# Far keys for 24 more queries, maxima without a join, and new orders at both ends of an attention and expert kernel

## The diff under test

- For the upper keys of query block 3 (queries 96 to 127), the first 24 queries take the far keys and the last 8 the true ones, each with four matmuls of their own; six of the eight matmuls with the relative table fall away.
- DVE no longer joins the halves of the maxima. PE turns both, each as soon as it is complete, and `max_cut` reduces over twice the columns.
- The masks of the FFN's inner rows (`hidden_masks`) stand next to the expert masks in the loop, before the first turn of the attention output.
- At the start, DVE normalises the first rows before it cuts the weights; the maxima of batches 0 and 1 are loaded by SP, not ACT; zeroing of Z[1] goes from POOL to ACT, and the third norm from DVE to ACT; score and maxima chunks are interleaved otherwise.
- At the end, the cuts of OC, X2F and HF go from POOL to DVE and ACT, half of the last `load_m` goes to SP, the last gate and up projection of PE comes before `down` of the batch before it (which gets a PSUM bank of its own), and several orders change.

```diff
+FARQ = (P - RIGHT) % QR
 ...
         def down_bank(bt, t):
-            return (MX[0], BC)[t] if ends(bt) else BB
+            return (MX[0], BC)[t] if ends(bt) else MX[1] if bt.b == NB - 2 else BB
 ...
@@ sync: the two first batches, and the end
+            load_m(x0, range(4))
             write_keys(x2)
             write_flat(x2)
             write_queries(x2)
             load_keys(x2)
             load_z(x2)
+            load_m(x1, range(4))
             load_r(x2)
 ...
-            for i in range(NB - 1, NB + 1):
-                step_all(i // 2, i % 2)
+            load_xb(xl)
+            load_m(xl, (2, 3))
+            store(xd)
+            store(xp)
 ...
@@ tensor: chunk
+                split = FARQ if rt == 1 and lb == NFAR else 0
+                if split:
+                    groups = groups[split // 4:]
                 for g in range(NG):
+                    o = bank[:, P * g:P * g + P].rearrange("p (j l) -> p j l", j=4)
+                    moving = Z[bt.b % 3][:, :, g, QR * lb:QR * lb + QR]
+                    if split:
+                        mm(o[:, :, 0:split], K4[bt.b % 3][:, g, L:LK], moving[:, :, 0:split],
+                           start=g == 0, stop=False, skip_group_check=True)
                     keys_of = K4[bt.b % 3][:, g, L:LK] if far else K4[bt.b % 3][:, g, P * rt:P * rt + P]
-                    last = mm(bank[:, P * g:P * g + P], keys_of,
-                              Z[bt.b % 3][:, :, g, QR * lb:QR * lb + QR],
-                              start=g == 0, stop=g == NG - 1 and not groups, skip_group_check=True)
+                    last = mm(o[:, :, split:QR], keys_of, moving[:, :, split:QR],
+                              start=g == 0 and not split, stop=g == NG - 1 and not groups, skip_group_check=True)
@@ tensor: max_turn
-                pe.wait_ge(s_mxc, bt.count(1, 1))
 ...
-                nc.tensor.transpose(BA[:, 0:P], MXC[:, :], I32[:, :]).then_inc(s_mt_full, 1)
+                for rt in range(NT):
+                    pe.wait_ge(s_tr, bt.count(NCH, NCH - 1 + rt))
+                    last = nc.tensor.transpose(BA[:, P * rt:P * rt + P], MXR[:, rt, :], I32[:, :])
+                last.then_inc(s_mt_full, 1)
@@ tensor: the end
             x2_turn(xl)
+            h_turn(xp)
             logits(xl)
-            h_turn(xp)
             experts(xl)
-            down(xp)
             gate_up(xl, 0)
             gate_up(xl, 1)
-            for t in range(NT):
-                h_turn_last(t)
+            h_turn_last(0)
+            down(xp)
+            h_turn_last(1)
 ...
@@ scalar
-            load_m(x0)          # before the third batch's rows are copied
 ...
-            load_m(x1)          # after the last exponentials of batch 0
 ...
+            hidden_high(xd)     # new: ACT writes the high half of HF
 ...
@@ vector
-                v.tensor_tensor(MXC[:, :], MXR[:, 0, :], MXR[:, 1, :], ALU.max).then_inc(s_mxc, 1)
 ...
-                v.tensor_reduce(MN[:, :], BA[:, 0:P].rearrange("p (q l) -> p l q", q=4), axis=AX_X,
+                v.tensor_reduce(MN[:, :], BA[:, 0:NT * P].rearrange("p (q l) -> p l q", q=4 * NT), axis=AX_X,
                                 op=ALU.max).then_inc(s_m16, 1)
 ...
@@ vector: step_all
-                max_join(i0)
                 max_cut(i0)
                 max_scale(i0)
                 masks(m2)
+                hidden_masks(m2)
                 out_turn(m1, 0)
 ...
                 out_back(m1)
-                hidden_masks(m2)
                 maxima(i1, 0)
@@ vector: the start
-            far_bias()
-            cut_projections()
             norm1(x0)
             rows_first()
+            cut_projections()
+            far_bias()
@@ vector: the end
             out_back(xp)
+            attention(xp)       # was on POOL
 ...
             norm2(xp)
+            rows2(xp)           # was on POOL
 ...
-            hidden_mask(xp)
+            hidden_mask_first(xp)
             masks(xl)
             rows_mask(xl, 0)
+            hidden_mask_of(1)
             rows_mask(xl, 1)
-            hidden_masks(xl)
-            result(xp)
             gates_scale_last(0)
             hidden_last(0)
+            hidden_masks(xl)
             gates_scale_last(1)
             hidden_last(1)
-            for t in range(NT):
-                hidden_mask_last(t)
+            hidden_mask_last(0)
+            result(xp)
+            hidden_mask_last(1)
```

More of the change, by code:

```diff
@@ L418, in load_keys, with load_m, store @@
                              wide_k[bt.par].rearrange("(g x) r t -> (x r) g t", g=NG)).then_inc(s_kl[bt.par], 16)
+            def load_m(bt, heads):
+                sp.wait_ge(s_m16, bt.count(2, 2))
+                sp.wait_ge(s_z[bt.par], bt.half(64, 64))
+                for j in heads:
+                    row = 32 * j + 3
+                    sp.dma_start(Z[bt.b % 3][row:row + 1, j, :, :].rearrange("o g (b l) -> o (g b) l", l=QR),
+                                 M16[32 * j:32 * j + 32, :]).then_inc(s_m[bt.par], 16)
+            def store(bt):
+                sp.wait_ge(s_yf, bt.count(1, 1))
+                sp.dma_start(out[bass.ds(bt.b, 1), :, :].rearrange("o (t p) d -> p (o t) d", p=P),
+                             Y[bt.par][:, :, :]).then_inc(s_y[bt.par], 16)
             def load_z(bt):
                 if bt.b == 2:
-                    sp.wait_ge(s_zero, 2)
+                    sp.wait_ge(s_zero, 1)
                 sp.wait_ge(s_qfd[bt.par], bt.by(-2).half(32, 32))
@@ L467, in step_all @@
                 late = Batch(trip, u - 2)
[L468 to L472, removed]
+                if late.there():
+                    store(late)
             load_xf(x2)
@@ L477, in _ @@
             for bt in (x0, x1):
-                sp.wait_ge((s_qzero, s_zero)[bt.b], 1)
+                sp.wait_ge(s_qzero, (1, 3)[bt.b])
                 sp.wait_ge(s_qd, bt.count(2, 2))
@@ L707, in h_turn_last @@
                 if t == 0:
-                    pe.wait_ge(s_yf, xp.count(1, 1))
+                    pe.wait_ge(s_ht, xp.count(1, 1))
                 turn(h_bank(xl, t), lambda s, t: H16[:, s, t, :, :].rearrange("p a i -> p (a i)"), s_ht_full, (t,))
@@ L998, in _ @@
             score_chunk(x1, 4)
-            for n in range(2, 5):
-                max_chunk(x2, n)
-                score_chunk(x1, n + 3)
+            max_chunk(x2, 2)
+            score_chunk(x1, 5)
+            max_chunk(x2, 3)
+            score_chunk(x1, 6)
+            max_chunk(x2, 4)
             max_chunk(x2, 5)
+            score_chunk(x1, 7)
+            max_chunk(x2, 6)
+            max_chunk(x2, 7)
             score_chunk(x1, 8)
[L1004 to L1008, removed]
+            max_chunk(x2, 8)
             max_chunk(x2, 9)
             x2_turn(x0)
+            score_chunk(x1, 9)
             max_chunk(x2, 10)
+            max_chunk(x2, 11)
+            score_chunk(x1, 10)
+            logits(x0)
+            max_chunk(x2, 12)
+            score_chunk(x1, 11)
+            max_chunk(x2, 13)
             score_chunk(x1, 12)
-            max_chunk(x2, 11)
-            logits(x0)
+            max_chunk(x2, 14)
             score_chunk(x1, 13)
-            for n in range(12, 16):
-                max_chunk(x2, n)
+            max_chunk(x2, 15)
             run(pe, step_all)
@@ L1026, in _ @@
             gate_up(xd, 0)
+            score_chunk(xl, 0)
+            score_chunk(xl, 1)
             gate_up(xd, 1)
-            for n in range(0, 4):
-                score_chunk(xl, n)
+            score_chunk(xl, 2)
             project_out(xp)
-            for n in range(4, 9):
+            for n in range(3, 10):
                 score_chunk(xl, n)
             h_turn(xd)
-            for n in range(9, 12):
+            for n in range(10, 13):
                 score_chunk(xl, n)
             x2_turn(xp)
-            for n in range(12, 14):
-                score_chunk(xl, n)
+            score_chunk(xl, 13)
             logits(xp)
@@ L1124, in load_m @@
                 act.wait_ge(s_z[bt.par], bt.half(64, 64))
-                for j in range(4):
+                for j in range(2 if ends(bt) else 4):
                     row = 32 * j + 3
@@ L1265, in weight_sum, with hidden_high @@
                 copy(RP1[:, :], REX[:, :], ACT.Copy, scale=0.5, bias=0.5).then_inc(s_rex, 1)
+            def hidden_high(bt):
+                act.wait_ge(s_h, bt.count(2, 2))
+                act.wait_ge(s_ht_full, bt.by(-1).count(1, 1))
+                copy(H16[:, 0, :, :, :], HF[:, :, :].rearrange("p t (o i) -> p t o i", o=1).to_broadcast([P, NT, 2, NI]),
+                     ACT.Copy).then_inc(s_h16, 1)
             def gate_tanh_last(t):
@@ L1288, in _ @@
                  WARM[:, 0:2].bitcast(F32).to_broadcast([P, 4 * (L + 1)]), ACT.Copy).then_inc(s_qzero, 1)
+            copy(Z[1][:, :, :, :].rearrange("p j g l -> p (j g l)").bitcast(F32),
+                 WARM[:, 0:2].bitcast(F32).to_broadcast([P, 2 * NG * L]), ACT.Copy).then_inc(s_qzero, 1)
             act.wait_ge(s_cst, 32)
@@ L1339, in _ @@
```

(89 more changed lines are left out.)

11 lines of the change are left out of this document (2 added, 9 removed).

## The computation

```python
attn = einsum('bhld,bhrd->bhlr', q, k) * scale
dist = clip(arange(L)[None, :] - arange(L)[:, None], -LEFT, RIGHT) + LEFT   # LEFT 64, RIGHT 8
rel = einsum('bhld,lrd->bhlr', q, dist_emb[dist]) * scale
out = einsum('bhlr,bhrd->bhld', softmax(attn + rel), v)        # then @ Wo.T + bo, added to x
...
logits = layernorm(x) @ gate_w.T                               # 8 experts
sel, rw = argmax(logits), sigmoid(max(logits))
xs = layernorm(x) * (rw * (sel == e))                          # for each expert e
out = out + (xs @ w_up[e].T) * silu(xs @ w_gate[e].T) @ w_down[e].T
```

## Baseline

| | us |
|---|---|
| time, median of 3 runs | 456.19 (455.17 to 457.91) |
| the profiled execution's own time | 458.92 |
| its span in the profile | 457.1 |
| PE busy | 413.7 (90%) |
| DVE busy | 378.3 (83%) |
| ACT busy | 259.8 (57%) |
| POOL busy | 179.4 (39%) |

### One profiled run, no edit

The page is one execution under the profiler, slowest core; times in us unless marked ns, Lnnn a source line. Parts: engine busy times, 40 slices in busy tenths (PEclk is TensorE's granted clock), DMA queues, the critical chain, the costliest instruction groups (busy, mean ns, idle before and its releaser), DMA issues.

```text
span 457.1 us, 18876 instructions
## 1 busy us (share of the span) xinstructions
PE 413.7 (90%) x7875; PEld 357.7 (78%) x7875; DVE 378.3 (83%) x979; ACT 259.8 (57%) x547; POOL 179.4 (39%) x315
## 2 busy tenths in 40 slices
PE   4985969899999999999999999999999999997865
PEld 1775848688897979797979888897979797977734
DVE  6578745898998889898989898988989888995775
ACT  3633646567484848485847667484848483646211
POOL 6357623344261706171625344351706160405020
PEclk9899898999999999999999999999999999999968
DMA  7410481928476665839192849466675839010000
GB/s 228 139 24 3 139 180 40 240 39 247 85 220 112 199 130 166 167 121 207 42 255 71 226 73 253 78 211 121 184 146 160 159 122 198 4 25 3 11 4 24
DMA packets 84278, 57.78 MB, mean 126 GB/s; under 512 B 7776, under 2 KB 76256, under 8 KB 84064
## 3 DMA queue, kind: packets, MB, share of 16 engines
q1 hardware_dynamic: 81120, 56.43, 49.2%
q10 hardware_dynamic: 3072, 0.14, 0.5%
HBM read 31.31 MB, written 24.77 MB: 123 GB/s over the span
## 4 chain that ended last, share of the span: by engine, by line
PE 54%; DVE 29%; issue 6%; ACT 3%; DMA 3%; POOL 2%; ACTq 1%; SPq 0%; DVEq 0%; POOLq 0%
DVE MXR L1647 14%; PE MX L532 7%; PE SC L532 6%; PE MX L539 5%; PE PO L671 5%; PE SC L539 5%; PE BC L671 4%; DMA Z<-M 3%; PE BA L518 2%; PE BA L520 2%; PE BA L519 2%; PE BB L518 2%; DVE XM L1795 2%; PE BB L520 2%; PE BB L519 2%
## 5 line engine op out<-in xcount | busy, mean ns | idle before, releaser
L1647 DVE TRANSPOSE_TENSOR_REDUCE MXR<-MX 128x16 f32<-128x512 f32 x256 | 176.6, 703 | 28.4 <-PE MX L539 24.9
L1074 ACT ACTIVATE PT<-SC 128x512 f32<-128x512 f32 x248 | 142.1, 601 | 39.1 <-PE SC L539 36.0
L532 PE MATMUL MX<-Z,K 128*128 128x128 f16 x1056 | 103.5, 221 | 9.1 <-DVE MXR L1647 5.5
L532 PE MATMUL SC<-Z,K 128*128 128x128 f16 x992 | 97.0, 221 | 6.2 <-DMA Z<-M 3.5
L532 PEld LDWEIGHTS MX<-Z,K 128*128 128x128 f16 x1056 | 64.5, 98 | 17.5 <-DVE MXR L1647 16.4
L539 PE MATMUL MX<-R,TZ 128*128 128x64 f16 x1456 | 73.0, 192 | 0.0
L532 PEld LDWEIGHTS SC<-Z,K 128*128 128x128 f16 x992 | 62.0, 98 | 10.1 <-ACT PT L1074 6.1
L539 PE MATMUL SC<-R,TZ 128*128 128x64 f16 x1360 | 68.5, 193 | 0.0
L1983 POOL TENSOR_SCALAR OC<-OC 128x256 f16<-128x256 f32 x15 | 6.1, 408 | 148.8 <-DVE OC L1630 148.8
L539 PEld LDWEIGHTS MX<-R,TZ 128*128 128x128 f16 x1456 | 60.7, 98 | 0.0
L539 PEld LDWEIGHTS SC<-R,TZ 128*128 128x128 f16 x1360 | 56.9, 98 | 0.0
(11 more groups left out here) (274 smaller groups left out, 844.4 us busy)
## 6 DMA issues: line engine op xcount, KB each, us to landing
turned_q<-QA SPq DMA_DIRECT2D x28, 512.0 KB, 4.4
R<-turned_q SPq DMA_DIRECT2D x56, 256.0 KB, 5.6
K<-wide_k SPq DMA_DIRECT2D x14, 384.0 KB, 6.5
flat_q<-QK SPq DMA_DIRECT2D x28, 128.0 KB, 2.1
Z<-flat_q SPq DMA_DIRECT2D x56, 64.0 KB, 3.7
wide_k<-QK SPq DMA_DIRECT2D x14, 192.0 KB, 2.1
XF<-in_x SPq DMA_DIRECT2D x16, 128.0 KB, 6.2
XB<-in_x SPq DMA_DIRECT2D x16, 128.0 KB, 5.8
```

What stands on the lines that cost most here:

```text
L532: last = mm(bank[:, P * g:P * g + P], keys_of, Z[bt.b % 3][:, :, g, QR * lb:QR * lb + QR], start=g == 0, stop=g == NG - 1 and not groups, ...
L1074: copy(PT[:, rt, :, QR * lb:QR * lb + QR], score_bank(bt, n)[:, :].rearrange("p (h l) -> p h l", h=NH), ACT.Exp, scale=SCALE).then_inc(s_e ...
L1647: v.tensor_reduce(MXR[:, rt, :].rearrange("p (j g b) -> p g j b", j=4, b=8)[:, :, :, lb], MX[n % 2][:, :].rearrange("p (h l) -> p h l", l= ...
```

## On the chip

The edit saved 2.5% of the run time.

The kernel takes 444.99 us (median of 4 runs, 443.58 to 446.65) against 456.74 us of the kernel before beside it (4 runs, 455.17 to 457.91): 11.75 us less, a ratio of 0.9746 with a 95% interval of 0.970 to 0.9792.

The account below looks back on a forecast made before the run. It took the loop as bound by PE, 97% busy, with the chain passing through DVE where the maxima end. Loop 3.5, start 3 and end 3 made some 9.5 us, taken as 8.7 for overlapping waits: 447.5 us, range 442.5 to 453.0.

Parts of the forecast that it names:

- the start: Kernel start: maxima of batch 1 sent by SP some 3 us earlier, smaller pieces under 1 us; counted as 3 us.
- the loop: Loop steps: join and matmul savings, less PE's wait behind the masks, give 0.25 to 0.3 us for 13 steps, 3.5 us.
- the end: Kernel end: POOL's 1.38 us cut goes to DVE, the 1.28 us warm-up falls into a wait; with other cuts about 3 us.
- The first rows, the norm and ACT's queue: Kernel start: the edits to the first rows, the norm and ACT's queue together add under 1 us of gain.
- Sent by SP, the maxima of batch 1: Kernel start: sent by SP once they exist, these maxima land by the time PE needs them, some 3 us earlier.
- the forecast's case for the other side: Masks' wait costs the loop 6.5 us; SP's in-order queue delays batch 2's relative rows, eating the start's gain; about 460 us.
- Without the join PE goes on 0.35 us earlier: Loop, where the maxima end: dropping DVE's 0.30 us join lets PE go on about 0.35 us earlier.
- Six fewer matmuls: Loop, relative table: six matmuls fewer and four more with keys save some 0.08 us a chunk, 0.15 us a step.
- The early masks make PE wait: Loop, before the gate projection: masks moved forward make PE wait up to 0.5 us; the later maxima recover most of it.

## Review

### Why the prediction was right, and which steps of it were not

The forecast was 447.5 us, 8.7 us faster, with a range of 442.5 to 453.0; measured were 444.99 us, 11.75 us less than the 456.74 us beside it. The direction and the range held. Of its three terms the start was too small by half or more, the loop too large by more than half, and the end about right. The sum came out near because the two misses have opposite signs; that part is luck.

**The main cause.** More than half of the gain is the start: the cut of the maxima of batch 2, after which the loop's rhythm sets in, came 6.8 us earlier in the profiled executions, and about 9 us earlier where PE's granted clock between 58 and 73 us was alike (a mean of 0.89; 79.27 us with only the inner masks back at their old place in the loop, 88.38 us in the kernel before). The largest single piece shown there is that POOL no longer zeroes two buffers while DVE prepares the first rows and weights. Beside that zeroing of 3.55 us DVE's cast of the weights took 3.83 us, without it 0.42 us. With only the zeroing moved, the kernel before took 454.21 us, a ratio of 0.9947 (0.9926 to 0.9969), and its first queries were ready 3.4 us earlier. That is 2.4 us of the 11.75; the rest of the start is made of the smaller pieces below.

The Trainium skill says in "SBUF — State Buffer", section "SBUF: two separate sides", that VectorE and GpSimd take a shared pair of ports as "an **exclusive lock**, not a bandwidth split", with VectorE needing it in its two-port modes or, with two inputs in SBUF, against a GpSimd operation that reads SBUF. The traces agree: casts and scalings of the rows that started beside a zeroing ended 0.1 to 0.3 us after the end of one, while a subtraction with two SBUF inputs took 0.70 us beside the zeroing and away from it.

**The first rows, the norm and ACT's queue add under 1 us.** This step of the forecast failed, and is the large miss. The first queries alone came 3.3 us earlier. The forecast took the length of the cast of the weights, 3.83 us for 520 columns, as its cost; that a cast of 256 columns right behind it took 0.29 us, and that it lay beside POOL's zeroing of 3.55 us, was to be seen in the timelines. The order of rows and weights, which was the visible edit, was worth nothing by itself (445.64 us with it undone). Undoing the zeroing alone moved the queries by 0.8 us, since PE otherwise waits 2.1 us for a table that SP loads; undoing both moved them by 2.5 us. In the time the zeroing alone cost 2.2 us (447.15, in an interval that overlaps) and both 3.15 us (448.14, in an interval that just overlaps). From the queries to the first cut of the maxima a further 1.4 us were saved, 0.8 us of which were lost again with only the join put back. A second such hold, 1.19 us in place of 0.18 us for scaling the first maxima beside POOL's blocks, went as well, and with four DMAs issued by ACT ahead of its next copy the copy came 1.3 us later.

**Sent by SP, the maxima of batch 1 land 3 us earlier.** The first score chunk of batch 1 did start earlier: at 58.0 us where it was 62.5 us with these loads on ACT. But little of it arrived: PE then idled 2.94 us before the first maxima chunk of batch 2, and its granted clock was 0.50 for the next 6 us:

```profile
63.00:66.00 3.00, 2.78 (x25) 2.41 (x26) 0.72 (x1) 0.39 (x2) 0.00 (x0) 0.50 0.01 3
66.00:69.00 3.00, 3.00 (x39) 3.00 (x37) 2.19 (x6) 1.56 (x5) 2.12 (x2) 0.50 0.02 5
```

The columns are PE, PEld, DVE, ACT and POOL busy, then the granted clock, the DMA share and GB/s; 0.50 is the lower of PE's two levels, 1.2 GHz. The loads by SP are not what brought this: the kernel before idles 3.18 us in front of that first score chunk and has a clock of 0.55 from 69 to 72 us. With the loads on ACT again and the same mean clock (0.77 from 58 to 73 us), the cut of batch 2 came 1.1 us later: that, and not 3 us, is what the landmarks show for this step. With SP's two loads swapped the idle was 2.54 us, ahead of the score chunk, and the time 444.87 us. That SP's queue would give part of the gain back was the forecast's case for the other side. It happened in form, for PE's idle stands ahead of the maxima of batch 2 in place of the score chunk of batch 1, and is about as long as with the loads on ACT (2.94 against 2.98 us).

**Without the join PE goes on 0.35 us earlier in each step.** This failed. The attention output behind PE's turn also needs the last exponentials, which ended 0.09 us before it started with the join and without. With the join put back, a step was 24.38 us against 24.37 us. In the kernel before the exponentials ended at 211.21 us and PE's turn at 211.18 us; the chain of waits followed PE's order back to the turn and the join, though the join's removal could not bring the next operation forward.

**Six fewer matmuls save 0.15 us a step.** The step shows none of it. In the loop of the kernel after, the changed chunk is shorter (0.33 us, from 217.72 to 218.05 us, where eight matmuls with the table and four with keys take 0.46 us), but the time does not reach the step. It was not undone by itself; the finding is a difference: without the join, with the split and with the masks where they were before, a step takes 24.49 us, and before any of this 24.48 us. A likely reason, not tested: in the kernel before, the chunk lies in a stretch of 8.6 us, from 219.9 to 228.5 us, in which DVE is never idle, so that PE's time there was not what counted, though the chain of waits runs over PE from 224.3 us on. No run has the early masks without the split, so whether the split has a part in the 0.1 us that the masks show below stays open.

**The early masks make PE wait up to 0.5 us.** This failed, and the sign was wrong. PE waits for the masked rows only once in the loop, for 0.2 us; the masks take 0.87 us in place of 1.45 us, now that POOL's cut of the attention output (0.41 and 0.71 us) no longer runs beside them, and DVE reaches the first maxima of the step 1.18 us ahead of PE. With them put back, a step took 24.49 us in place of 24.37 us. That difference is as large as the whole gain of the loop, 1.6 us in place of the forecast 3.5 us.

**At the end about 3 us.** The size was about right: 3.3 us in the two profiled executions, 1.5 to 4 us over all of them. POOL's cut of 1.38 us became 0.30 us on DVE. The warm-ups of 1.28 us fell into a wait, but they were not a cost of every execution: in the kernel before they ran at a granted clock of 0.50, and the gate projection followed right behind them; with the same end, in the kernel before with only the zeroing moved, they ran at full clock and PE then waited for DVE's masked rows in any case (PE's timeline, before and then that run).

```profile
445.46 1.49 PE L514 MATMUL MX<-WARM 128*128 128x512 f16 x3
446.74 0.31 PE L518 MATMUL BA<-W,XM 128*128 128x128 f16 x1
```

```profile
439.80 0.81 PE L514 MATMUL MX<-WARM 128*128 128x512 f16 x3
441.05 0.22 PE L518 MATMUL BA<-W,XM 128*128 128x128 f16 x1 [0.44 <-DVE XM L1797]
```

No run took the end apart.

Not settled: 0.6 us up to the first cut and about 1 us between the cuts of batches 0 and 1, where the new order of score and maxima chunks and the third norm on ACT were not undone; and what SP's loads of the first maxima are worth in the time, 0 to 2 us (446.82 us with them on ACT, in an interval that overlaps).

### What to carry to other kernels

Compare the length of each DVE operation in a chain with others of its form and size; one that is some times too long beside a running POOL operation may be a wait, and moving that POOL operation can gain time though it never stands on the path itself: here 0.5% for two zeroings. Before you count on removing a link of the chain, look for what else the next operation needs and when that ends: here a second releaser, which ended 0.1 us before the next operation, made 0.3 us a step worth nothing. Undoing one edit at a time can show too little where two edits hide each other behind a third limit; undo them together too, or make one alone in the kernel before. Before you compare landmarks of single executions, compare the granted clock up to there: here it moved the cut of batch 2 by 2 us between the same orders.

### What the runs showed of the hardware that was not expected

- Which operation of DVE is held is a matter of tenths of a microsecond: a cast that started at 5.19 us, ahead of POOL's zeroing at 5.60 us, took 0.42 us, one that started at 5.35 us, 0.01 us behind the zeroing, took 3.83 us and was held over both buffers.
- The hold falls on small operations too: scaling 32 columns took 1.19 us beside POOL's multiplications of 1.2 us and 0.18 us without them.
- It seems to go both ways: POOL's cut of X2F's 256 columns took 1.38 us at the end of the kernel before, where it started 0.18 us behind DVE's multiplications with the inner masks (418.87 us), and 0.41 us in the median of its 15. No run tests this by itself.
- After an idle of PE of 1.9 to 3.2 us at the start, the mean granted clock from 58 to 73 us was 0.89 in eight profiled executions and 0.77 in two, one of them with the same orders up to there as one of the eight.
